# Second attention: order of the small turning products, output products in fours, row sums as products with ones

### What does this kernel compute?

```python
s = jnp.einsum('bihd,bjhd->bhij', k, k) * scale          # keys by keys, strictly lower
e = jnp.exp(s - m); p = e / denom
L = p * beta[..., None]
u = solve_triangular(L + I, v, lower=True)
sc = jnp.einsum('bihd,bjhd->bhij', q, k) * scale         # queries by keys, lower
attn = jax.nn.softmax(sc, axis=-1)
o = jnp.einsum('bhij,bhjd->bihd', attn, u).reshape(B, T, HID)
return o @ Wo
```

### What does the change do?

Three things. The turning products go round the four 32-partition groups of the output in their inner loop, where they went through one group after the other. The output products go in fours over the four groups, in two steps instead of four, and beside them the same products with ones in place of u leave the row sums, spread over the 16 columns of each head, in bank 6; VectorE takes the reciprocal of that bank and multiplies. The row sums of the QK exponentials are no longer accumulated on ScalarE, and their inversion, turn and copy are gone. The first half of `turn_inverse` is put two steps later.

```diff
-        TURN_INVERSE, OUT_INVERSE = (19, 23), (20, 23)
+        TURN_INVERSE, OUT_INVERSE = (21, 23), (22, 23)
-        ATTEND = {32 + n: range(4 * n, 4 * n + 4) for n in range(4)}
-        INVERT_DEN, TURN_DEN, OUT_DEN, WEIGH_O, PROJECT, ADD = 32, 33, 34, 36, 37, 37
+        FOURS = [range(8 * c + i, 8 * c + 8, 2) for c in range(2) for i in range(2)]
+        ATTEND = {32: FOURS[0:2], 33: FOURS[2:4]}
+        WEIGH_O, PROJECT, ADD = 36, 37, 37
...
+                pool.memset(one_of_two[:], 0.0).then_inc(ones_set, 1)
+                pool.wait_ge(ones_set, 1)
+                pool.memset(one_of_two[:, 0:HD], 1.0).then_inc(ones_set, 1)
+                pool.memset(one_of_two[:, 3 * HD:4 * HD], 1.0).then_inc(ones_set, 1)
...
-                    for q in range(P // BLOCK):
-                        rows = slice(BLOCK * q, BLOCK * (q + 1))
-                        for c in range(HB, BLOCK) if part == 0 else ():
-                            pe.matmul(lower_turned[rows, c - HB, :], columns[:, c, :], k.ident[:, BLOCK * q + HB:BLOCK * (q + 1)],
+                    quarters = [slice(BLOCK * q, BLOCK * (q + 1)) for q in range(P // BLOCK)]
+                    for c in range(HB, BLOCK) if part == 0 else ():
+                        for rows in quarters:
+                            pe.matmul(lower_turned[rows, c - HB, :], columns[:, c, :], k.ident[:, rows.start + HB:rows.stop],
                                       start=True, stop=True, skip_group_check=True)
-                        for n, c in enumerate(LEFT[part]):
+                    for n, c in enumerate(LEFT[part]):
+                        for rows in quarters:
                             last = pe.matmul(left_turned[part][rows, n, :], columns[:, c, :], k.ident[:, rows], start=True,
...
-                    for g in range(4):
-                        for r in range(HB):
+                    for r in range(HB):
+                        for g in range(4):
                             last = pe.matmul(inverse_turned[half][BLOCK * g:BLOCK * (g + 1), r, :], rows_of[:, HB * half + r, :],
                                              blocks[:, g, :, :, :], start=True, stop=True, skip_group_check=True)
...
-                    for h in heads:
-                        rows = slice(2 * HD * (h % 8 // 2), 2 * HD * (h % 8 // 2 + 1))
-                        at = S * (h // 8)
-                        pe.matmul(k.ps[rows, 7, at:at + S], u_padded(0, h), a[:, h, 0:S], start=h < 8 and h % 2 == 0,
-                                  stop=False, skip_group_check=True)
-                        last = pe.matmul(k.ps[rows, 7, at + P:at + S], u_padded(1, h), a[:, h, S:S + P], start=False,
-                                         stop=True, skip_group_check=True)
+                    for some in heads:
+                        for bank in (6, 7):
+                            for t in range(TPB):
+                                for h in some:
+                                    rows = slice(2 * HD * (h % 8 // 2), 2 * HD * (h % 8 // 2 + 1))
+                                    first = S * (h // 8) + P * t
+                                    left = u_padded(t, h) if bank == 7 else one_of_two[:, 2 * HD * (h % 2):2 * HD * (h % 2 + 1)]
+                                    last = pe.matmul(k.ps[rows, bank, first:S * (h // 8 + 1)], left, a[:, h, S * t:S + P * t],
+                                                     start=h < 8 and h % 2 == 0 and t == 0, stop=t == 1, skip_group_check=True)
...
-                def turn_den(b):
-                    pe.wait_ge(den_ready, b + 1)
-                    for c in range(KC):
-                        for t in range(TPB):
-                            last = pe.transpose(k.ps[:, 6, (c * TPB + t) * P:(c * TPB + t + 1) * P],
-                                                ot[:, c, t * P:(t + 1) * P], k.ident[:])
-                    last.then_inc(den_turned, 1)
...
+                            sums = {"accum_out": den[:, b % 2, head + i, t:t + 1]} if kind == KK else {}
                             last = act.activation(e[:, at % 2, i, cols], bank[:, cols], ACT.Exp,
-                                                  bias=nmax[:, kind, head + i, t:t + 1],
-                                                  accum_out=den[:, kind, b % 2, head + i, t:t + 1])
+                                                  bias=nmax[:, kind, head + i, t:t + 1], **sums)
...
-                        act.activation(ot[:].rearrange("p c s -> p (c s)"), k.ps[:, 6, :], ACT.Copy).then_inc(den_out, 1)
...
-                def invert_den(b):
-
-                    link(dve.reciprocal(rden[:], den[:, QK, b % 2, :, :]))
+                def weigh_o(b):
+
+                    dve.wait_ge(o_product, b + 1)
                     if b >= 1:
                         dve.wait_ge(wo_product, b)
...
-                    dve.wait_ge(den_out, b + 1)
-                    dve.wait_ge(o_product, b + 1)
                     flat = ot[:].rearrange("p c s -> p (c s)")
+                    dve.reciprocal(flat, k.ps[:, 6, :]).then_inc(den_ready, 1)
+                    dve.wait_ge(den_ready, b + 1)
                     dve.tensor_tensor(flat, k.ps[:, 7, :], flat, ALU.mult).then_inc(o_ready, 1)
```

More of the change, by code:

```diff
@@ L1115, in attention1 @@
         r_product, r_ready, u_product, u_out = sem("r_product"), sem("r_ready"), sem("u_product"), sem("u_out")
[L1116 to L1119, removed]
+        o_product, o_ready, den_ready, wo_product, added = (
+            sem("o_product"), sem("o_ready"), sem("den_ready"), sem("wo_product"), sem("added"))
+        diag_out, scaled, u_zeroed, ones_set = sem("diag_out"), sem("scaled"), sem("u_zeroed"), sem("ones_set")
         identb = tmp("identb", [P, P], BF16)
@@ L1270, in attention1 @@
         nmax = tmp("nmax", [P, 2, HN, TPB], F32)
-        den = tmp("den", [P, 2, 2, HN, TPB], F32)
+        den = tmp("den", [P, 2, HN, TPB], F32)
+        one_of_two = tmp("one_of_two", [P, 4 * HD], F32)
         rden = tmp("rden", [P, HN, TPB], F32)
@@ L1360, in _ @@
                 pool.memset(u[:], 0.0).then_inc(u_zeroed, 1)
+                pool.memset(one_of_two[:], 0.0).then_inc(ones_set, 1)
+                pool.wait_ge(ones_set, 1)
+                pool.memset(one_of_two[:, 0:HD], 1.0).then_inc(ones_set, 1)
+                pool.memset(one_of_two[:, 3 * HD:4 * HD], 1.0).then_inc(ones_set, 1)
+                pool.wait_ge(ones_set, 3)
                 link = make_link(pool, d_step)
@@ L1486, in turn_inverse @@
                         if b >= 1:
-                            pe.wait_ge(den_out, b)
+                            pe.wait_ge(den_ready, b)
                             pe.wait_ge(u_out, 16 * b)
@@ L1541, in attend @@
                 def attend(b, heads):
-                    if heads[0] == 0:
+                    if heads[0] == FOURS[0]:
+                        pe.wait_ge(ones_set, 3)
                         pe.wait_ge(u_out, 16 * (b + 1))
@@ L1547, in attend @@
                     a = et[QK][b % 2]
-                    for h in heads:
-                        rows = slice(2 * HD * (h % 8 // 2), 2 * HD * (h % 8 // 2 + 1))
-                        at = S * (h // 8)
-                        pe.matmul(k.ps[rows, 7, at:at + S], u_padded(0, h), a[:, h, 0:S], start=h < 8 and h % 2 == 0,
-                                  stop=False, skip_group_check=True)
-                        last = pe.matmul(k.ps[rows, 7, at + P:at + S], u_padded(1, h), a[:, h, S:S + P], start=False,
-                                         stop=True, skip_group_check=True)
-                    if heads[-1] == HN - 1:
-                        last.then_inc(o_product, 1)
-                def turn_den(b):
-                    pe.wait_ge(den_ready, b + 1)
-                    for c in range(KC):
-                        for t in range(TPB):
-                            last = pe.transpose(k.ps[:, 6, (c * TPB + t) * P:(c * TPB + t + 1) * P],
-                                                ot[:, c, t * P:(t + 1) * P], k.ident[:])
-                    last.then_inc(den_turned, 1)
+                    for some in heads:
[7 more added lines that the diff above has]
+                                                     start=h < 8 and h % 2 == 0 and t == 0, stop=t == 1, skip_group_check=True)
+                    if heads[-1] == FOURS[-1]:
+                        last.then_inc(o_product, 1)
                 def project(b):
@@ L1590, in _ @@
                         attend(b, heads)
-                    if due(step, TURN_DEN) >= 0:
-                        turn_den(due(step, TURN_DEN))
                     if due(step, TURN_S) >= 0:
@@ L1641, in _ @@
                 for step in range(LAST):
-                    done = due(step, OUT_DEN)
-                    if done >= 0:
-                        act.wait_ge(den_turned, done + 1)
-                        act.activation(ot[:].rearrange("p c s -> p (c s)"), k.ps[:, 6, :], ACT.Copy).then_inc(den_out, 1)
                     if step < PAIRS:
@@ L1666, in factors @@
```

(4 more changed lines are left out.)

### Where does the old version spend its time?

One profiled execution on the slowest core, in us unless ns is written; L12 is line 12 of the kernel. 1 busy time (PEld: TensorE's weight loads), 2 busy tenths in 40 slices (PEclk: granted clock), 3 DMA queues, 4 the chain that ended last, 5 costly groups with the idle time before them and its releaser, 6 DMA issues. The chain is left out here.

```text
span 1120.3 us, 24515 instructions
## 1 busy us (share of the span) xinstructions
PE 917.9 (82%) x9059; PEld 673.0 (60%) x9059; DVE 643.7 (57%) x1625; ACT 415.4 (37%) x1146; POOL 312.1 (28%) x535
## 2 busy tenths in 40 slices
PE   7898523999999999377868997997988723799997
PEld 4698421666666666265747876876867513455554
DVE  3477576544444443164255474385385666788887
ACT  2443221333333333135564373274240014344544
POOL 0200101445454444234263052062000000244442
PEclk9999755999999999778798898799768565899999
DMA  4000450565555422329251050000000030244441
GB/s 142 6 1 1 148 183 17 132 159 145 146 126 121 102 49 44 81 43 149 67 66 21 3 87 2 2 4 1 3 3 2 3 103 15 85 126 126 126 126 51
DMA packets 65130, 78.92 MB, mean 70 GB/s; under 512 B 20838, under 2 KB 54758, under 8 KB 64774
## 3 DMA queue, kind: packets, MB, share of 16 engines
q1 hardware_dynamic: 56006, 64.83, 22.2%
q0 software_dynamic: 9024, 12.71, 6.6%
HBM read 57.66 MB, written 11.74 MB: 62 GB/s over the span
## 5 line engine op out<-in xcount | busy, mean ns | idle before, releaser
L1615 ACT ACTIVATE a_e<-ps,a_nmax 128x128 f32<-128x128 f32 (+1 forms) x256 | 104.4, 422 | 163.1 <-DVE a_nmax L1661 163.0
L873 PE MATMUL ps<-e_w,e_xgt 128*128 x376 | 159.8, 549 | 1.4 <-ACT e_xgt L924 1.4
L1661 DVE TENSOR_REDUCE a_nmax<-ps 128x2 f32<-128x256 f32 (+1 forms) x128 | 65.2, 551 | 121.3 <-PE ps L1430 119.5
L1928 POOL TENSOR_TENSOR e_wb<-e_staged,one 128x768 bf16<-128x768 f32 x44 | 64.6, 1467 | 132.4 <-PE ps L2020 132.4
L822 POOL DMA_INDIRECT e_total<-e_y,e_ids x47 | 75.8, 1612 | 89.1 <-DMA e_total<-e_y,e_ids 56.2
L873 PEld LDWEIGHTS ps<-e_w,e_xgt 128*128 128x128 f32 x376 | 68.8, 193 | 41.0 <-issue 38.7
L894 PE MATMUL ps<-e_w,e_ht 128*128 x376 | 89.5, 381 | 1.0 <-ACT e_ht L933 0.8
L2067 ACT ACTIVATE e_sg<-ps 128x512 bf16<-128x512 f32 x96 | 57.3, 597 | 76.7 <-PE ps L2037 76.5
L1027 DVE COPY e_id_back<-ps 128x2 f32<-128x2 f32 x47 | 7.5, 159 | 135.8 <-PE ps L852 135.1
L1442 PE MATMUL ps<-ident,a_e 128*128 128x128 f32 x384 | 62.3, 305 | 28.1 <-ACT a_et L1638 27.0
L814 POOL DMA_INDIRECT e_xg<-e_rows,e_ids x47 | 51.2, 1089 | 117.8 <-DVE e_ids L1030 108.0
(11 more groups left out here) (283 smaller groups left out, 1924.5 us busy)
## 6 DMA issues: line engine op xcount, KB each, us to landing
e_staged<-in_e_w SPq DMA_DIRECT2D x48, 384.0 KB, 3.0
a_lt<-a_et SPq DMA_DIRECT2D x54, 128.0 KB, 5.9
e_w<-in_e_gate SPq DMA_DIRECT2D x16, 384.0 KB, 3.7
e_w<-in_e_up SPq DMA_DIRECT2D x16, 384.0 KB, 4.7
e_w<-in_e_down SPq DMA_DIRECT2D x16, 384.0 KB, 5.1
a_lt<-a_dqk SPq DMA_DIRECT2D x18, 128.0 KB, 5.0
x<-in_x SPq DMA_DIRECT2D x1, 1024.0 KB, 8.6
e_w<-in_e_gate SPq DMA_DIRECT2D x16, 64.0 KB, 3.6
```

Of the source, the lines that this page charges most:

```text
L873: last = pe.matmul(k.ps[:, 2 * (b % 2) + m, 0:H0], xgt[:, b % 2, c, :], w[:, bass.ds(expert_of[b] % W0RING, 1), at:at + H0].rearrange("p a ...
L1615: last = act.activation(e[:, at % 2, i, cols], bank[:, cols], ACT.Exp, bias=nmax[:, kind, head + i, t:t + 1], accum_out=den[:, kind, b % 2 ...
L1661: dve.tensor_reduce(nmax[:, kind, head:head + 2, t], pair[:, :, cols], AX.X, ALU.max, negate=True)\
L1928: pool.tensor_tensor(self.w[:, j, :], self.staged[:, j, :], self.k.one[:].broadcast_to([P, WCOLS]), ALU.mult)\
```

### How long did it take before?

| | before |
|---|---|
| device time, median of 3 | 1126.07 us (1125.56 to 1128.64) |
| the profiled execution: its time, its span | 1122.08 us, 1120.3 us |
| TensorE busy in the span | 917.9 us (82%) |
| VectorE, ScalarE, GpSimd busy | 643.7, 415.4, 312.1 us |
| mean granted TensorE clock | 0.871 |
| head pairs of the second attention scored and turned | about 520 to 850 us of the span |
| its last batch, without head pairs beside it | to about 905 us |

### What happened to the run time?

The edit saved 4.7% of the run time.

The changed kernel takes 1072.71 us, median of 4 executions (1070.01 to 1080.89), beside 1126.4 us before: a ratio of 0.9533, 95% interval 0.9475 to 0.9591. That is some 54 us less, where 70 us less was forecast, and inside the range. The gain lies wholly in the second attention: in the two profiled executions the time from its first scores to its last addition falls by 47.8 us (514.76 to 902.28 us before, 515.83 to 855.59 us after), and the span by 46.7 us.

The account below looks back on a forecast made before the run. The second attention was taken as paced by ScalarE, which idles while TensorE works off turning products. Sum: 1126 - 70 (turning) - 12 (output) + 12 (reciprocal) = 1056 us, range 1030 to 1098.

Parts of the forecast that it names:

- The turning products are on the path: Second attention: ScalarE idles 11.41 us behind the blocks' first part, 6.11 and 6.22 us behind the inverse's halves, first batch.
- Going round the four output groups: Turning products of blocks and inverse: 20 ns spacing saves 19 us a batch, 77 us over four, 70 us counted.
- On the other side: Turning products: strided weight reads set 54 to 62 ns, reordering gains nothing; about 1138 us; chance of slower 0.09.
- The output in fours: Output products: twice as many, four at a time, without row-sum turn and copies, save 3 us a batch, 12 in all.
- The reciprocal of 512 elements: VectorE, ahead of later maxima and in the last batch wholly on the path: about 3.3 us each, some 12 in all.
- The accumulations saved on ScalarE: ScalarE, row sums no longer accumulated: saving counted as 0 to 5 us, since other waits catch up.

### Why was the prediction right, and which terms were off?

The main cause of the measured outcome is the order of the turning products. With that order alone put into the old kernel, the time fell from 1126.31 to 1067.46 us, 58.9 us, more than the 54 us of the whole change; with everything but the order, it rose by 7.6 us. The order acted through the spacing, the busy time per record: from 54 and 60 to 62 ns down to 24 to 27 ns. The granted clock of TensorE, which rose in the same steps, did not set the spacing: in the old order 128 records of the inverse took 6.88 us at a mean clock of 0.75 and 6.81 us at 1.00. What the higher clock gave to the work behind them was not measured apart; in the first batch the scores right behind the blocks took 0.99 us at 1.00, where they took 1.77 us at 0.50.

- *The turning products are on the path, since ScalarE stands idle behind them.* Right. Its waits behind the blocks and the two halves of the inverse in the first batch fell from 11.41, 6.11 and 6.22 us to 5.88, 2.82 and 1.75 us.
- *Going round the four output groups brings the spacing from 54 and 62 ns to 20 ns.* Right in mechanism, off in size, and the main miss: it came to 24 to 27 ns. With the order alone the busy time of these lines over the four batches fell from 118.0 to 52.7 us, by 65.3 us where 77 us were reckoned, and 58.9 us of it reached the time where 70 us were reckoned. The share that reaches the time was right (58.9 of 65.3 us, reckoned 70 of 77 us); the 20 ns, estimated upwards from the solve's products at 14 ns, was not. What kept the spacing up is the stride of the weights, shown for the blocks: with packed weights, that is 32 neighbouring columns, in the new order their records came 11 and 15 ns apart. For the inverse no run packed them.
- *On the other side: the strided weight reads, not the order, set the spacing, so that the new order gains nothing.* Half true as a mechanism, wrong as a forecast. Packed weights alone, in the old order, took the spacing of the blocks from 60 to 62 ns down to 36 to 37 ns; the order alone took it to 24 to 27 ns; both together to 11 to 15 ns. Each works without the other. The prediction treated them as alternatives.
- *The output in fours, with twice the products, saves 12 us.* Off: about 7 us came out, by the difference between the turning order alone (1067.46 us) and the whole change with a copy in place of the reciprocal (1060.5 us). The intervals of the two overlap, though every execution of the one (1065.14 to 1069.3 us) was longer than every one of the other (1059.26 to 1061.73 us), so the sign is safer than the size. The copy itself stands on VectorE with 0.69 us a batch, which the 7 us have already paid. The products themselves did as hoped. In TensorE's timeline, before and after, one step's output products and the scores that follow them:

```profile
656.31 0.62 PE L1551 MATMUL ps<-a_et,a_u 128*32 128x256 f32 x2
...
658.40 0.33 PE L1421 MATMUL ps<-a_lt 48*128 48x128 f32 x2
```
```profile
634.28 0.86 PE L1564 MATMUL ps<-a_et,a_one_of_two 128*32 128x256 f32 x16
634.95 0.83 PE L1564 MATMUL ps<-a_et,a_u 128*32 128x256 f32 x16
635.60 0.83 PE L1564 MATMUL ps<-a_et,a_one_of_two 128*32 128x256 f32 x16
636.25 0.83 PE L1564 MATMUL ps<-a_et,a_u 128*32 128x256 f32 x16
637.01 0.33 PE L1428 MATMUL ps<-a_lt 48*128 48x128 f32 x2
```

  Four heads took 658.40 - 656.31 = 2.09 us; eight heads, each with its row sums, take 637.01 - 634.28 = 2.73 us. That is four times the products in 1.31 times the time, 3.1 times as fast. The Trainium skill's page "TensorE: Matmul & The Clock Gate", section "Measured speedup vs the span model", has 2.38 for three output groups of 32 with 512 moving columns; the trace agrees with its direction and has 3.1 for four groups with 256 and 128. What was won seems partly lost a few steps later, where TensorE waits for VectorE before the projection whatever it did earlier (with the copy in place of the reciprocal still 2.67 us, and ScalarE 7.01 us), and where the projection runs at half the clock: 3.78 us at a granted clock of 0.50 in all four batches of the kernel after, where three of the four took 1.99 to 2.00 us at 1.00 before. The prediction had no term for this.
- *The reciprocal of 512 elements takes about 3.3 us, ahead of later maxima, and costs some 12 us in all.* Right: 3.36 us each, and with a copy in its place the time fell by 12.2 us, from 1072.71 to 1060.5 us. That is what it costs beyond a copy: four times 2.67 us on VectorE make 10.7 us, and in the last batch the projection behind it also fell from 3.78 to 1.99 us, with the granted clock at 1.00 in place of 0.50. The Trainium skill's page "VectorE: DVE Perf Modes", section "First, the fixed hardware budget", describes the reciprocal as an iterative division with a repeat count of 8. The trace has 3.36 us for it and 0.69 us for a copy of the same 512 elements; that the repeats make the difference no run here shows.
- *The accumulations saved on ScalarE count for little.* Right where it can be read: in the last three batches the steps 11 to 15, in which they are gone, differ between the two kernels by at most 0.25 us each, but for one that is 0.82 us longer after; in the first batch these five steps together are 1.3 us shorter (13.1 us before, 11.8 us after).

The sum then reads: 1126.3 - 59 (forecast 70) - 7 (forecast 12) + 12 (forecast 12) = 1072. The three terms are differences between runs in a row, so they add up to the measured time by construction, and each term is tested only by its own two runs. Both savings were set too high, and the two misses of 11 and 5 us add up to the 16 us between 1056 and 1072 us.

What stays open: why packed weights in the new order leave 4.0 and 4.1 us of TensorE's idle time that the profile calls only issue, and so how much of the read's cost could be had; and why the projection of the new output runs at the lower clock.

### What carries over to other kernels?

Judge small products by the spacing of their records (busy time over count), not by the duration of one, and look for a like shape in the same trace that is spaced closer: here the solve's products, already going round the four output groups, showed what an exchange of two loops could bring. Then change the order and the layout of the stationary tile as two separate things: for the blocks the order closed the spacing by a factor of 2.3 to 2.5, the packed layout by 1.7 in the old order and by 1.8 to 2.2 in the new. And when a division moves onto a wide tile, price it by its own row and by whose next work stands behind it: 3.36 us on VectorE, four times and with what it held up, cost 12 us more than a copy would have, and so more than the 7 us that the rest of the new output saved.

### What did the runs show of the hardware that was not expected?

- A stationary tile of 32 fp32 columns that is read with a stride of 32 elements spaces its products at 60 to 62 ns where neighbouring columns give 36 to 37 ns, in the same order and with the same numbers of records.
- The granted clock changed with these edits, but not in step with the spacing. Over the two steps that turn the blocks it was 0.61 to 0.77 in the four batches with the strided read in the old order, 1.00 in all four with packed weights in the old order, and 0.95 to 1.00 in the kernel after; with the new order alone it was 1.00 in three batches and 0.83 in the last, with both at once 0.82 in three and 1.00 in the last. In the first batch of the kernel before, TensorE was busy on the blocks from 544 us without a gap, and from 546 to 553 us the clock was 0.50. The profile doesn't show why.
- In the old order the spacing of the strided products did not depend on that clock: 54 ns a record at a mean of 0.75, 53 ns at 1.00 (the two halves of the first batch's inverse). The projection's wide records did: eight took 1.99 us at 1.00 and 3.78 us at 0.50.
- In the new order each record lasts longer (267 ns in place of 233 for the inverse) while the line as a whole takes less than half the time.
